# Chebyshev stage: the first hop's tiles placed between the tiles of the embeddings' similarity, and that similarity as two row tiles of 32

## The chip, the cores and the metric

The kernel runs on one core of one Trainium2 chip. Its time is the device time in microseconds of one execution. PE is TensorE (its weight loads are listed as PEld), DVE is VectorE, ACT is ScalarE, POOL is GpSimd, SP is SyncE, which here only issues DMAs.

## The reference, cut to what matters

Four graph layers run one after the other on `x` (8 batches, 1024 nodes, 64 channels) with one adjacency matrix. Each adds its result to its input and normalises the rows. The change lies in the last layer, where `lap` is that adjacency matrix:

```python
support_set = [jnp.eye(N, dtype=x.dtype), lap]
support_set.append(2.0 * lap @ support_set[-1] - support_set[-2])
apt = jax.nn.softmax(jax.nn.relu(node_embeddings @ node_embeddings.T), axis=1)
support_set.append(apt)
...
weights = jnp.einsum('nd,dkio->nkio', node_embeddings, weights_pool)
bias = node_embeddings @ bias_pool
x_g = jnp.einsum('knm,bmc->bknc', supports, x)
out = jnp.einsum('bnki,nkio->bno', x_g, weights) + bias
```

`node_embeddings` is 1024 x 16. So there are two hops over the graph (x1 = lap x, and x2 = 2 lap x1 - x), a softmax over the similarity of all pairs of nodes (`apt`), which is applied to x too, and a product with weights that depend on the node.

## The kernel before, in words

`adaptive_chebyshev` is the last of five blocks. A barrier stands ahead of it, so none of its instructions starts before the block of `causal_steps` has ended. The 1024 nodes are NT = 8 tiles of P = 128 partitions. Within the block each engine has its own instruction list, written out by hand; only semaphores order the engines against each other, and an engine never passes a waiting instruction.

PE's list before:

1. Eight transposes (L1686) turn the embeddings into `embedT` (16 partitions x 1024); ACT copies them out of PSUM (L1779).
2. **Similarity.** For each tile t: two fp32 matmuls (L1696) with 16 contracted rows, 128 columns and 512 moving columns each fill `ps_a[0]`. ACT takes the relu (L1784), DVE the row maximum (L1818), ACT the exponential (L1788) into `probs`. Then PE transposes the tile before it (8 transposes, L1703) into `ps_a[1]`, and DVE copies it to `aptT` (L1821). There is one `relu` buffer, so relu of tile t waits for the exponential of tile t-1, and the matmuls of tile t wait for relu of tile t-1.
3. **Bias.** Eight small matmuls (L1709) with 16 rows into `ps_b[0]`, copied out by DVE (L1825).
4. **Branch.** PE waits for the adjacency matrix, for x and for `k_x_rest` = 8, reads the flag `weighted` and branches (L1738, L1739). `weighted` is 0 for these inputs, so the `Else` side runs.
5. **First hop** (`apply_short`, L1734): 16 matmuls for each of 8 tiles, 128 x 128 weights of the transposed adjacency and 512 moving columns in the one-pass fp32r form. x is split into a high and a rest part, two matmuls per source tile. ACT copies x1 out twice (L1792, L1793), DVE writes the rest part of x1 (L1831, semaphore `k_x1_rest`). `ps_b` has two buffers.
6. **Second hop** (L1734 again, with `x1_parts`), then `aptT` times x (L1718), then 64 units of transposes and products with the pooled weights (L1761, L1771).

POOL makes `ident`, then, once all of x has landed, splits x into `x_parts` (L1671, L1673), tile after tile; the last one makes `k_x_rest` = 8. SP issues the embeddings, the bias pool, x in eight DMAs, the adjacency matrix and the weights, in this order.

Of the kernel before, what the change touches and what calls it, by code (L numbers as in the profile page):

```python
# [12 lines left out]
P = 128  # L13
# [1577 lines left out]
def adaptive_chebyshev(nc, bank, io, adjT_dram, weighted, x_in, x_out):  # L1591
# [6 lines left out]
    D = io["L3_gnn_node_embeddings"].shape[1]  # L1598
    ctx = ExitStack()
    with ctx:  # L1600
# [7 lines left out]
        embed = sb("k_embed", [P, NT, D])  # L1608
        embedT = sb("k_embedT", [D, N])
# [24 lines left out]
        setup = events(bank, "k_adj_loaded k_x_loaded k_e_loaded k_b_loaded k_w_loaded k_zeroed k_ident_ready k_half_ready "  # L1634
# [4 lines left out]
        def by_batch(v):  # L1639
            return v.rearrange("p (b c) -> p b c", c=C)  # L1640
# [4 lines left out]
        with nc.Block() as block:  # L1645
# [3 lines left out]
            def _(sp):  # L1649
                sp.dma_start(embed[:, :, :], io["L3_gnn_node_embeddings"].rearrange("(t p) d -> p t d", p=P)).then_inc(e["k_e_loaded"], 16)  # L1650
# [13 lines left out]
            def _(pool):  # L1664
                make_identity(pool, ident, e["k_zeroed"], e["k_ident_ready"], 0)
# [16 lines left out]
            def _(pe):  # L1682
                pe.wait_ge(e["k_ident_ready"], 1)
                pe.wait_ge(e["k_e_loaded"], 16)
                for t in range(NT):
                    mm = nc.tensor.transpose(ps_a[0][0:D, t * P:(t + 1) * P], embed[:, t, :], ident[:, :])  # L1686
                mm.then_inc(e["k_eT_ready"], 1)
                pe.wait_ge(e["k_eT_copied"], 1)

                for t in range(NT + 1):  # L1690
                    if t < NT:
                        if t >= 1:
                            pe.wait_ge(e["k_relu_ready"], t)
                        for m in range(2):
                            cols = slice(m * HN, (m + 1) * HN)
                            mm = nc.tensor.matmul(ps_a[0][:, cols], embedT[:, t * P:(t + 1) * P], embedT[:, cols], start=True, stop=True)  # L1696
                        mm.then_inc(e["k_s_ready"], 1)
                    if t >= 1:
                        pe.wait_ge(e["k_p_ready"], t)
                        if t >= 2:  # L1700
                            pe.wait_ge(e["k_pt_copied"], t - 1)
                        for s in range(NT):
                            mm = nc.tensor.transpose(ps_a[1][:, s * P:(s + 1) * P], probs[(t - 1) % 2][:, s * P:(s + 1) * P], ident[:, :])  # L1703
                        mm.then_inc(e["k_pt_ready"], 1)


                pe.wait_ge(e["k_b_loaded"], 16)
                for t in range(NT):
                    mm = nc.tensor.matmul(ps_b[0][:, t * C:(t + 1) * C], embedT[:, t * P:(t + 1) * P], pool_b[:, :], start=True, stop=True)  # L1709
                mm.then_inc(e["k_bias_ready"], 1)  # L1710

                def apply(matrixT, source, ready, copied, before):

                    for t in range(NT):
                        if before + t >= 2:
                            pe.wait_ge(*copied(t))
                        for s in range(NT):
                            mm = nc.tensor.matmul(ps_b[t % 2][:, :], matrixT[:, s, t * P:(t + 1) * P], source(s),  # L1718
                                                  start=(s == 0), stop=(s == NT - 1))
                        mm.then_inc(ready, 1)  # L1720

                pe.wait_ge(e["k_adj_loaded"], 16)
                pe.wait_ge(e["k_x_loaded"], 16 * NT)
                pe.wait_ge(e["k_bias_copied"], 1)
                pe.wait_ge(e["k_x_rest"], NT)

                def apply_short(parts, ready, before, copied):

                    for t in range(NT):
                        if before + t >= 2:  # L1730
                            pe.wait_ge(*copied(t))
                        for s in range(NT):
                            for q in range(2):
                                mm = nc.tensor.matmul(ps_b[t % 2][:, :], adjT_short[:, s, t * P:(t + 1) * P], parts[:, s, q, :],  # L1734
                                                      start=(s == 0 and q == 0), stop=(s == NT - 1 and q == 1))
                        mm.then_inc(ready, 1)

                any_weights = pe.value_load(weighted[0:1, 0:1], min_val=0, max_val=1)  # L1738
                with pe.If(any_weights == 1):  # L1739
                    apply(adjT, lambda s: g01[:, s, :, 0, :], e["k_x1_ready"], lambda t: (e["k_x1_rest"], t - 1), 0)  # L1740
                    pe.wait_ge(e["k_x1_rest"], NT)
                    apply(adjT, lambda s: g01[:, s, :, 1, :], e["k_x2_ready"], lambda t: (e["k_x2_copied"], t - 1), 0)
                with pe.Else():
                    apply_short(x_parts, e["k_x1_ready"], 0, lambda t: (e["k_x1_rest"], t - 1))
                    pe.wait_ge(e["k_x1_rest"], NT)
                    apply_short(x1_parts, e["k_x2_ready"], 0, lambda t: (e["k_x2_copied"], t - 1))
                pe.wait_ge(e["k_x2_copied"], NT)
                pe.wait_ge(e["k_pt_copied"], NT)
                apply(aptT, lambda s: g01[:, s, :, 0, :], e["k_x3_ready"], lambda t: (e["k_x3_copied"], t - 1), 0)
# [27 lines left out]
            def _(act):  # L1777
                act.wait_ge(e["k_eT_ready"], 1)
                nc.scalar.activation(embedT[:, :], ps_a[0][0:D, :], ACT.Copy).then_inc(e["k_eT_copied"], 1)  # L1779
                for t in range(NT):  # L1780
                    act.wait_ge(e["k_s_ready"], t + 1)
                    if t >= 1:
                        act.wait_ge(e["k_p_ready"], t)
                    nc.scalar.activation(relu[:, :], ps_a[0][:, :], ACT.Relu).then_inc(e["k_relu_ready"], 1)  # L1784
                    act.wait_ge(e["k_max_ready"], t + 1)
                    if t >= 2:
                        act.wait_ge(e["k_pt_ready"], t - 1)
                    nc.scalar.activation(probs[t % 2][:, :], relu[:, :], ACT.Exp, bias=row_max[:, t:t + 1],  # L1788
                                         accum_out=row_sum[:, t:t + 1]).then_inc(e["k_p_ready"], 1)
                for t in range(NT):  # L1790
                    act.wait_ge(e["k_x1_ready"], t + 1)
                    nc.scalar.activation(g01[:, t, :, 1, :], ps_b[t % 2][:, :].rearrange("p (b c) -> p b c", c=C), ACT.Copy).then_inc(e["k_x1_copied"], 1)  # L1792
                    nc.scalar.activation(x1_parts[:, t, 0, :], ps_b[t % 2][:, :], ACT.Copy).then_inc(e["k_x1_high"], 1)  # L1793
# [20 lines left out]
            @block.vector  # L1814
            def _(dve):
                for t in range(NT):
                    dve.wait_ge(e["k_relu_ready"], t + 1)
                    nc.vector.tensor_reduce(row_max[:, t:t + 1], relu[:, :], AX.X, ALU.max, negate=True).then_inc(e["k_max_ready"], 1)  # L1818
                    if t >= 1:
                        dve.wait_ge(e["k_pt_ready"], t)  # L1820
# [114 lines left out]
```

## Time and profile before

| | before |
|---|---|
| median of 3 runs | 3412.09 us (3411.65 to 3414.17) |
| the profiled execution, its own time | 3410.94 us |
| its span, first to last instruction | 3408.9 us |
| busy share of the span: PE, DVE, ACT, POOL | 83%, 73%, 58%, 54% |
| mean granted TensorE clock | 0.909 |
| first transposes of the block's embeddings | at 2978.6 us of the span |
| end of the second hop | 3101.4 us |

The shares are averages over five blocks that have nothing in common. The change touches some 95 us of the span, and only what stands there counts. The clock is given as a share of full speed: 1.00 is 2.4 GHz, 0.50 is 1.2 GHz, the engine's two levels.

### The profile page before, as it was taken

Reading aid. Unit: us, or ns where it says so; the run is one execution under the profiler, and the core shown is the slowest. Engines: PE = TensorE matmul, PEld = TensorE weight load, DVE = VectorE, ACT = ScalarE, POOL = GpSimd, SP = SyncE. Lnnn points to the kernel's source line nnn. Section 1 sums busy time; section 2 is a strip of 40 time slices with the busy share of each in tenths; the row PEclk is TensorE's granted clock in tenths of the full one; section 3 lists DMA queues with packets and bytes.
Section 4 is the critical chain, followed back from the end, with each engine's and each line's share of the span. In section 5 each row is a group of like instructions: output and inputs, shape, how many; then the busy total and the mean of one; then the engine's idle time right before and its main releaser. Section 6 shows DMA issues by size and latency. Waiting matters only on the chain. (4 is left out here: it accounts for less than half of the span.)

```text
span 3408.9 us, 64746 instructions
## 1 busy us (share of the span) xinstructions
PE 2825.8 (83%) x26735; PEld 1399.5 (41%) x26735; DVE 2488.1 (73%) x2756; ACT 1987.8 (58%) x2680; POOL 1835.6 (54%) x1396
## 2 busy tenths in 40 slices
PE   3776776776774899999998999999899839699998
PEld 2432433333332344444444444444444427555443
DVE  4595794894893788888888888888888621220898
ACT  0495694693791677787776877778677621130111
POOL 0395593693792566766667666676666533310000
PEclk7798888888886899999999999999999969869999
DMA  4000000000002202002020010202001030120000
GB/s 157 6 1 7 7 1 7 6 0 6 6 0 65 32 2 33 2 2 36 2 36 2 16 22 2 36 2 36 2 2 21 4 99 1 37 76 1 3 10 13
DMA packets 170360, 67.91 MB, mean 20 GB/s; under 512 B 155490, under 2 KB 164962, under 8 KB 170082
## 3 DMA queue, kind: packets, MB, share of 16 engines
q1 hardware_dynamic: 170082, 63.96, 8.9%
q8 instruction: 204, 3.34, 0.4%
q14 instruction: 74, 0.61, 0.1%
HBM read 49.26 MB, written 14.68 MB: 19 GB/s over the span
## 5 line engine op out<-in xcount | busy, mean ns | idle before, releaser
L1264 DVE CUSTOM_DVE_ANT_0 g_tile<-g_ps_s,g_fence 128x1024 f32<-128x1024 f32 x576 | 705.1, 1224 | 123.7 <-PE g_ps_s L971 43.6
L1276 DVE STREAM_TRANSPOSE g_turned<-g_tile 128x1024 f32<-128x1024 f32 x576 | 714.5, 1241 | 81.1 <-POOL g_tile L1228 44.9
L1228 POOL TENSOR_TENSOR g_tile<-g_tile,g_row_inv 128x1024 f32<-128x1024 f32 x360 | 684.5, 1901 | 28.2
L1101 ACT ACTIVATE g_tile<-g_tile,g_least 128x1024 f32<-128x1024 f32 x576 | 663.2, 1157 | 62.3 <-DVE g_least L1264 62.0
L647 POOL TENSOR_TENSOR h_weighted<-h_elu,h_coef 128x1024 f32<-128x1024 f32 x256 | 610.7, 2386 | 126.6 <-DVE h_elu L622 95.1
L971 PE MATMUL g_ps_s<-g_x_fold,g_query 64*128 64x512 f32 x2048 | 580.0, 645 | 41.7 <-DVE g_least L1264 40.6
L1222 POOL TENSOR_TENSOR g_row_inv<-g_row_sum,g_minus_one 128x1 f32<-128x1 f32 x576 | 315.8, 552 | 524.7 <-ACT g_tile L1101 524.4
L1002 PE MATMUL g_ps_m<-g_turned,g_x_value 32*64 32x256 f32 x16384 | 527.4, 384 | 34.2 <-ACT g_part L1163 28.8
L1002 PEld LDWEIGHTS g_ps_m<-g_turned,g_x_value 32*64 32x64 f32 x16384 | 343.0, 132 | 320.3 <-issue 272.4
L583 PE MATMUL h_ps_c<-h_hT_high,h_pick 128*128 128x512 f32 x512 | 250.4, 489 | 165.6 <-DVE h_gate_h L612 59.0
L622 DVE SCALAR_TENSOR_TENSOR h_elu<-h_ps_m,h_reluv 128x1024 f32<-128x1024 f32 x256 | 313.4, 1224 | 33.4 <-ACT h_ps_m L638 9.1
L1108 ACT ACTIVATE g_tile<-g_tile,g_row_inv 128x1024 f32<-128x1024 f32 x216 | 247.5, 1146 | 109.5 <-POOL g_row_inv L1222 108.8
L971 PEld LDWEIGHTS g_ps_s<-g_x_fold,g_query 64*128 64x128 f32 x2048 | 162.3, 188 | 298.0 <-issue 190.5
L583 PEld LDWEIGHTS h_ps_c<-h_hT_high,h_pick 128*128 128x128 f32 x512 | 106.9, 209 | 310.4 <-DVE h_gate_h L612 93.7
L1771 PE MATMUL k_ps_a<-k_pool_w,k_gT 128*128 128x512 f32 x512 | 230.3, 593 | 0.0
L584 PE MATMUL h_ps_c<-h_hT_rest,h_pick 128*128 128x512 f32 x512 | 227.3, 444 | 0.0
L1679 POOL TENSOR_TENSOR k_rstd<-k_var,k_minus_half 128x8 f32<-128x8 f32 x8 | 13.1, 1638 | 386.8 <-DVE k_var L1866 386.8
L1117 ACT ACTIVATE g_mixed<-g_ps_m 128x512 f32<-128x512 f32 x144 | 78.1, 594 | 218.6 <-PE g_ps_m L1002 218.6
L593 PE MATMUL h_ps_g<-h_weighted,h_collect 128*32 128x512 f32 x1024 | 160.1, 755 | 32.7 <-POOL h_weighted L647 32.4
L399 POOL TENSOR_TENSOR h_hT_rest<-h_hT,h_hT_high 128x1024 fp32r<-128x1024 f32 x4 | 13.0, 3256 | 229.3 <-ACT h_hT_high L479 229.3
L1771 PEld LDWEIGHTS k_ps_a<-k_pool_w,k_gT 128*128 128x128 f32 x512 | 92.4, 190 | 92.4 <-issue 92.3
L1010 PE MATMUL g_ps_m<-g_mixed,g_w_head 128*128 128x512 f32 x256 | 127.0, 618 | 1.2 <-ACT g_mixed L1117 1.2
(308 smaller groups left out, 4058.0 us busy)
## 6 DMA issues: line engine op xcount, KB each, us to landing
g_x_value<-x SPq DMA_DIRECT2D x32, 256.0 KB, 6.2
g_h_value<-g_hidden SPq DMA_DIRECT2D x32, 256.0 KB, 5.6
a_adj<-in_adj SPq DMA_DIRECT2D x8, 512.0 KB, 6.8
adjT<-a_adjT SPq DMA_DIRECT2D x8, 512.0 KB
h_adjT<-adjT SPq DMA_DIRECT2D x1, 4096.0 KB, 15.3
g_graph<-in_adj SPq DMA_DIRECT2D x1, 4096.0 KB
c_adjT<-adjT SPq DMA_DIRECT2D x1, 4096.0 KB, 12.9
k_adjT<-adjT SPq DMA_DIRECT2D x1, 4096.0 KB
```

The source lines that it names most:

```text
L583: nc.tensor.matmul(ps_c[i % 2][:, cols], pick[:, feature(i), :], hT_high[:, cols], start=True, stop=False)
L622: nc.vector.scalar_tensor_tensor(elu1[i % 2][:, :], ps_e[:, :], 1.0, reluv[i % 2][:, :], ALU.min, ALU.add).then_inc(f["h_elu_ready"], 1)
L647: nc.gpsimd.tensor_tensor(weighted[(j % 2) * QUADS + g][:, :], elu1[i % 2][:, :], coef[:, :], ALU.mult).then_inc(f["h_w_ready"], 1)
L971: mm = nc.tensor.matmul(ps_s[n % 2][:, r * HN:(r + 1) * HN], query[index(u) % 2][half, i * P:(i + 1) * P], score_rhs(u)[half, :], start=Tr ...
L1002: mm = nc.tensor.matmul(ps_m[k * C:(k + 1) * C, g, 0:NT * ROWS], value(u)[rows, m, :], turned[index(u) % 2][rows, m, :, :].rearrange("p t ...
L1101: nc.scalar.activation(tile[k][:, :], tile[k][:, :], ACT.Exp, bias=least[k][:, :], scale=-1.0, accum_out=row_sum[k][:, :]).then_inc(e["g_p ...
L1108: nc.scalar.activation(tile[k][:, :], tile[k][:, :], ACT.Copy, scale=row_inv[k][:, :]).then_inc(e["g_scaled_act"], 1)
L1222: nc.gpsimd.tensor_tensor(row_inv[k][:, :], row_sum[k][:, :], minus_one[:, :], ALU.pow).then_inc(e["g_inverted"], 1)
L1228: nc.gpsimd.tensor_tensor(tile[k][:, :], tile[k][:, :], row_inv[k][:, :].broadcast_to([P, N]), ALU.mult).then_inc(e["g_scaled_pool"], 1)
L1264: nc.vector.tensor_tensor_reduce(out=tile[k][:, :], in0=ps_s[n % 2][:, :], in1=fence[:, i, :], scale=1.0, scalar=-LOWEST, op0=ALU.add, op1 ...
L1276: nc.vector.transpose(turned[index(u) % 2][:, :, i, :], tile[n % SLOTS][:, :].rearrange("p (m n) -> p m n", n=ROWS)).then_inc(e["g_turned" ...
L1771: mm = nc.tensor.matmul(ps_a[w % 2][:, cols], gT[w % 2][:, q, :], pool_w[:, q, m * D // 2:(m + 1) * D // 2, :].rearrange("p d o -> p (d o) ...
```

## The change

**Order on PE.** The branch is taken first, right behind the transposes of the embeddings; the similarity now stands inside both of its sides. Its loop `both_hops` runs over t = 0 to 10: similarity of tile t, transposes of tile t-1, and from t = 3 = `FIRST_HOP` on also the first hop's tile t-3. The bias matmuls stand at t = 3, behind the waits for the adjacency matrix, x and `k_x_rest` = 8. ACT and DVE have the same interleaving: the copies of first-hop tile t-4 stand between relu and exponential of tile t.

**Row tiles.** The embeddings are loaded twice, into columns 0 to 15 and 32 to 47 of `embed2`, which POOL first sets to 0, so that `embedT` has 48 partitions. The two matmuls of a similarity tile take their operands from partitions 0 to 15 and from 32 to 47, at the tile positions (0, 0) and (32, 0) of the array.

```diff
-                sp.dma_start(embed[:, :, :], ...).then_inc(e["k_e_loaded"], 16)
+                sp.wait_ge(e["k_e_zeroed"], 1)
+                for m in range(2):
+                    sp.dma_start(embed2[:, :, m * QUAD:m * QUAD + D], ...).then_inc(e["k_e_loaded"], 16)
...
+                nc.gpsimd.memset(embed2[:, :, :], 0.0).then_inc(e["k_e_zeroed"], 1)
                 make_identity(pool, ident, e["k_zeroed"], e["k_ident_ready"], 0)
...
+                def similar(t):
+                    if t >= 1:
+                        pe.wait_ge(e["k_relu_ready"], t)
+                    for m in range(2):
+                        rows = slice(m * QUAD, m * QUAD + D)
+                        mm = nc.tensor.matmul(ps_a[0][:, m * HN:(m + 1) * HN], embedT[rows, t * P:(t + 1) * P],
+                                              embedT[rows, m * HN:(m + 1) * HN], start=True, stop=True, tile_position=(m * QUAD, 0))
+                    mm.then_inc(e["k_s_ready"], 1)
...
+                def both_hops(first, second):
+                    for t in range(NT + FIRST_HOP):
+                        if t < NT:
+                            similar(t)
+                        if 1 <= t <= NT:
+                            turn(t - 1)
+                        if t == FIRST_HOP:
+                            pe.wait_ge(e["k_adj_loaded"], 16)
+                            pe.wait_ge(e["k_x_loaded"], 16 * NT)
+                            pe.wait_ge(e["k_x_rest"], NT)
+                            for s in range(NT):
+                                mm = nc.tensor.matmul(ps_b[0][:, s * C:(s + 1) * C], embedT[0:D, s * P:(s + 1) * P], pool_b[:, :], start=True, stop=True)
+                            mm.then_inc(e["k_bias_ready"], 1)
+                            pe.wait_ge(e["k_bias_copied"], 1)
+                        if t >= FIRST_HOP:
+                            if t - FIRST_HOP >= 2:
+                                pe.wait_ge(e["k_x1_rest"], t - FIRST_HOP - 1)
+                            first(t - FIRST_HOP)
+                    pe.wait_ge(e["k_x1_rest"], NT)
+                    for t in range(NT):
+                        if t >= 2:
+                            pe.wait_ge(e["k_x2_copied"], t - 1)
+                        second(t)
...
+                for t in range(NT + FIRST_HOP + 1):
+                    if t < NT:
+                        act.wait_ge(e["k_s_ready"], t + 1)
...
+                        nc.scalar.activation(relu[:, :], ps_a[0][:, :], ACT.Relu).then_inc(e["k_relu_ready"], 1)
+                    w = t - FIRST_HOP - 1
+                    if w >= 0:
+                        act.wait_ge(e["k_x1_ready"], w + 1)
+                        nc.scalar.activation(g01[:, w, :, 1, :], by_batch(ps_b[w % 2][:, :]), ACT.Copy).then_inc(e["k_x1_copied"], 1)
+                        nc.scalar.activation(x1_parts[:, w, 0, :], ps_b[w % 2][:, :], ACT.Copy).then_inc(e["k_x1_high"], 1)
```

On PE, the end of the similarity and the first hop stood like this before (a row is an instruction or several alike; the L1718 rows are the side of the branch that does not run):

```order
L1696 MATMUL k_ps_a<-k_embedT 128x512 x2
L1703 MATMUL k_ps_a<-k_ident,k_probs 128x128 x16
L1709 MATMUL k_ps_b<-k_pool_b,k_embedT 128x64 x8
L1738 TENSOR_LOAD weighted
L1738 ISA x2
L1739 COMPARE_AND_BRANCH
L1718 MATMUL k_ps_b<-k_g,k_adjT 128x512 x128
L1739 UNCONDITIONAL_BRANCH
L1734 MATMUL k_ps_b<-k_x_parts,k_adjT 128x512 x256
```

All of the similarity was done ahead of the branch, and the 256 matmuls of both hops (128 for each) followed in one piece.

In the changed kernel the side that runs reads so on PE, from the third similarity tile (the row x2 behind which the bias stands is the fourth):

```order
L1702 MATMUL k_ps_a<-k_embedT 128x512 x2
L1712 MATMUL k_ps_a<-k_ident,k_probs 128x128 x8
L1702 MATMUL k_ps_a<-k_embedT 128x512 x2
L1712 MATMUL k_ps_a<-k_ident,k_probs 128x128 x8
L1742 MATMUL k_ps_b<-k_pool_b,k_embedT 128x64 x8
L1726 MATMUL k_ps_b<-k_x_parts,k_adjT 128x512 x16
L1702 MATMUL k_ps_a<-k_embedT 128x512 x2
L1712 MATMUL k_ps_a<-k_ident,k_probs 128x128 x8
L1726 MATMUL k_ps_b<-k_x_parts,k_adjT 128x512 x16
```

The last three rows come four times in all; then follow the last transposes and 176 matmuls, three tiles of the first hop and the eight of the second.

On ACT the copies of first-hop tiles (to `k_g` and `k_x_parts`) now stand ahead of an exponential:

```order
L1803 ACTIVATE k_relu<-k_ps_a 128x1024
L1807 ACTIVATE k_g<-k_ps_b 128x8x64
L1808 ACTIVATE k_x_parts<-k_ps_b 128x512
L1813 ACTIVATE k_probs,k_row_sum<-k_relu,k_row_max 128x1024
L1803 ACTIVATE k_relu<-k_ps_a 128x1024
```

Before, all eight pairs of copies stood behind the last exponential.

## Rows read from the trace of the kernel before

**Rows 1.** Chain that ended last, around the change: start us, us, what

```profile
2976.19 2.28 DMA k_embed<-in_L_gnn_node_embeddings
...
2981.57 3.79 PE k_ps_a L1696 x4
...
2990.24 1.90 PE k_ps_a L1703 x8
2992.14 3.71 PE k_ps_a L1696 x4
...
3029.48 3.62 PE k_ps_b L1709 x16
...
3033.82 4.60 issue
3038.42 31.65 PE k_ps_b L1734 x128
...
3072.03 29.36 PE k_ps_b L1734 x128
...
3102.16 55.22 PE k_ps_b L1718 x128
```

**Rows 2.** Windows: length, busy us (instructions) by engine, granted clock, DMA share, GB/s

```profile
2981.57:3033.10 51.53, 48.66 (x112) 25.32 (x112) 18.90 (x16) 18.11 (x24) 14.64 (x16) 0.50 0.51 129
3038.42:3043.40 4.98, 4.98 (x12) 3.92 (x13) 0.00 (x0) 0.00 (x0) 0.00 (x0) 0.50 0.03 7
3043.40:3070.05 26.65, 26.65 (x118) 21.72 (x116) 4.84 (x7) 7.61 (x14) 0.00 (x0) 1.00 0.00 0
```

**Rows 3.** POOL's timeline: start us, us, instruction, idle before it

```profile
2976.20 0.20 POOL L45 MEMSET k_ident<- 128x128 f32 x1 [5.47 <-POOLq L1588]
...
2989.60 0.61 POOL L1671 CAST k_x_parts<-k_g 128x512 fp32r<-128x512 f32 x1 [12.70 <-DMA k_g<-x]
...
3003.62 1.27 POOL L1673 TENSOR_TENSOR k_x_parts<-k_g,k_x_parts 128x512 fp32r<-128x512 f32 x1
```

**Rows 4.** SP's queue, timeline of its DMA issues

```profile
2976.19 0.37 SPq L1650 DMA_DIRECT2D k_embed<-in_L_gnn_node_embeddings  x1
...
2977.24 8.71 SPq L1653 DMA_DIRECT2D k_g<-x  x8
```

**Rows 5.** Windows with the DMA rate, while the adjacency matrix lands

```profile
2996.00:2999.00 3.00, 3.00 (x10) 2.15 (x10) 2.06 (x2) 1.71 (x2) 2.91 (x3) 0.50 1.02 419
...
3001.00:3003.00 2.00, 2.00 (x9) 1.57 (x8) 0.46 (x1) 1.02 (x1) 1.92 (x4) 0.50 1.19 143
```

**Rows 6.** PE's timeline in the second layer's block: a score, a product, the next score

```profile
1160.61 1.13 PE L971 MATMUL g_ps_s<-g_x_fold,g_query 64*128 64x512 f32 x4
1161.67 1.98 PE L1010 MATMUL g_ps_m<-g_mixed,g_w_head 128*128 128x512 f32 x4
1163.58 0.70 PE L971 MATMUL g_ps_s<-g_x_fold,g_query 64*128 64x512 f32 x2
```

**Rows 7.** PE's timeline where such a score ran at the low clock

```profile
1822.30 2.08 PE L971 MATMUL g_ps_s<-g_x_fold,g_query 64*128 64x512 f32 x4 [3.21 <-DVE g_least L1264]
1824.31 0.73 PE L1002 MATMUL g_ps_m<-g_turned,g_x_value 32*64 32x256 f32 x8
```

**Rows 8.** ACT's timeline, first similarity tile, from relu to the end of the exponential

```profile
2985.39 1.02 ACT L1784 ACTIVATE k_relu<-k_ps_a 128x1024 f32<-128x1024 f32 x1 [3.87 <-PE k_ps_a L1696]
...
2988.75 0.19 ACT L1788 ACTIVATION_READ_ACCUMULATOR k_probs<-k_relu,k_row_max 128x1 f32 x1
```

**Rows 9.** PE's timeline: eight such transposes at the full clock

```profile
131.83 1.09 PE L463 MATMUL h_ps_c<-h_ident,h_coef_rows 128*128 128x128 f32 x8 [1.32 <-DVE h_coef_rows L557]
```

**Rows 10.** Windows: transposes alone at the start; full matmuls, idle, and the stretch behind

```profile
4.48:12.09 7.61, 7.61 (x48) 7.37 (x48) 7.40 (x7) 2.05 (x2) 0.00 (x0) 1.00 1.03 405
...
445.86:449.20 3.34, 1.40 (x5) 0.88 (x6) 3.14 (x4) 3.02 (x4) 3.21 (x2) 1.00 0.00 0
449.40:452.60 3.20, 3.20 (x16) 1.14 (x18) 3.10 (x3) 2.95 (x3) 3.06 (x2) 0.50 0.00 0
```

More of the change, by code:

```diff
@@ L1707, in _ @@
[L1707 to L1736, printed above, removed]
+                pe.wait_ge(e["k_b_loaded"], 16)
@@ new lines, in turn, with apply @@
+                def turn(t):
+                    pe.wait_ge(e["k_p_ready"], t + 1)
+                    if t >= 1:
+                        pe.wait_ge(e["k_pt_copied"], t)
+                    for s in range(NT):
+                        mm = nc.tensor.transpose(ps_a[1][:, s * P:(s + 1) * P], probs[t % 2][:, s * P:(s + 1) * P], ident[:, :])
+                    mm.then_inc(e["k_pt_ready"], 1)
+                def apply(t, matrixT, source, ready):
+                    for s in range(NT):
+                        mm = nc.tensor.matmul(ps_b[t % 2][:, :], matrixT[:, s, t * P:(t + 1) * P], source(s),
+                                              start=(s == 0), stop=(s == NT - 1))
+                    mm.then_inc(ready, 1)
@@ new lines, in apply_short @@
+                def apply_short(t, parts, ready):
+                    for s in range(NT):
+                        for q in range(2):
+                            mm = nc.tensor.matmul(ps_b[t % 2][:, :], adjT_short[:, s, t * P:(t + 1) * P], parts[:, s, q, :],
+                                                  start=(s == 0 and q == 0), stop=(s == NT - 1 and q == 1))
+                    mm.then_inc(ready, 1)
+                def both_hops(first, second):
[8 more added lines that the diff above has]
+                            pe.wait_ge(e["k_x_rest"], NT)
+                            for s in range(NT):
+                                mm = nc.tensor.matmul(ps_b[0][:, s * C:(s + 1) * C], embedT[0:D, s * P:(s + 1) * P], pool_b[:, :], start=True, stop=True)
[7 more added lines that the diff above has]
+                    for t in range(NT):
+                        if t >= 2:
+                            pe.wait_ge(e["k_x2_copied"], t - 1)
+                        second(t)
@@ L1778, in _ @@
                 act.wait_ge(e["k_eT_ready"], 1)
[L1779 to L1793, printed above, removed]
+                nc.scalar.activation(embedT[:, :], ps_a[0][0:DEEP, :], ACT.Copy).then_inc(e["k_eT_copied"], 1)
+                for t in range(NT + FIRST_HOP + 1):
+                    if t < NT:
+                        act.wait_ge(e["k_s_ready"], t + 1)
+                        if t >= 1:
+                            act.wait_ge(e["k_p_ready"], t)
+                        nc.scalar.activation(relu[:, :], ps_a[0][:, :], ACT.Relu).then_inc(e["k_relu_ready"], 1)
[4 more added lines that the diff above has]
+                        nc.scalar.activation(x1_parts[:, w, 0, :], ps_b[w % 2][:, :], ACT.Copy).then_inc(e["k_x1_high"], 1)
+                    if t < NT:
+                        act.wait_ge(e["k_max_ready"], t + 1)
+                        if t >= 2:
+                            act.wait_ge(e["k_pt_ready"], t - 1)
+                        nc.scalar.activation(probs[t % 2][:, :], relu[:, :], ACT.Exp, bias=row_max[:, t:t + 1],
+                                             accum_out=row_sum[:, t:t + 1]).then_inc(e["k_p_ready"], 1)
@@ L1815, in _ @@
             def _(dve):
[L1816 to L1819, printed above, removed]
+                for t in range(NT + FIRST_HOP + 1):
+                    if t < NT:
+                        dve.wait_ge(e["k_relu_ready"], t + 1)
+                        nc.vector.tensor_reduce(row_max[:, t:t + 1], relu[:, :], AX.X, ALU.max, negate=True).then_inc(e["k_max_ready"], 1)
+                    if 1 <= t <= NT:
```

66 lines of the change are left out of this document (28 added, 38 removed).

## The prediction, as it was made before the result was known

> **What bounds the kernel now.** I read the chain that ended last first, since the page's shares mix five blocks. From the embeddings' DMA to the end, the chain hardly leaves PE [rows 1]: similarity and its transposes from 2981.57 us, bias, the branch, first hop from 3038.42, second hop from 3072.03, and after that work that the change does not touch. So every microsecond by which the second hop starts earlier comes off the total, if nothing behind it moves. I then asked what PE does in these 90.5 us (3072.03 - 2981.57).
>
> A similarity tile takes 3.71 us, its transposes 1.90, a period of 5.61 for eight tiles. One tile's way through relu, maximum and exponential is 3.55 us (2985.39 to 2988.75 + 0.19) [rows 8], less than the period: in this stage PE itself is the limit. The windows say why it is slow: the granted clock is 0.50, 1.2 GHz, over the whole similarity and bias, although PE is busy 48.66 of 51.53 us [rows 2]. What it does there is two thirds matmuls with 16 of 128 rows. The first hop starts at 0.50 too and stands at 1.00 from 3043.40 on [rows 2]; it takes 31.65 us where the second, with the same 128 matmuls, takes 29.36 [rows 1]. The low start costs 2.29 us, and a tile at full clock is 29.36 / 8 = 3.67.
>
> **The change, part by part.**
>
> *Row tiles.* The trace has the same form with tiles of 64 rows, in the second layer's scores: two fp32 matmuls of 512 columns, on two halves of the array, four records. At full clock the next full-array matmul starts 1.06 us after the pair (1160.61 to 1161.67) [rows 6]; the low clock gives 2.01 [rows 7]. The four full-array passes behind the pair (L1010) take 1.91 us to the next score, and four passes of the similarity take 3.71 at the low clock now. So two tiles do run side by side, and I take 2.0 us low and 1.06 full for one similarity tile. Going back into tiles costs something as well: a full-array pass of 512 columns is 55.22 / 128 = 0.43 us [rows 1], four are 1.72, and L1010's last 1.91 to the next score (1161.67 to 1163.58), so 0.19 more. The bounds of this price are 1.06 (side by side) and 1.06 + 2 x 0.43 = 1.92 (one after the other); I take the first, since the form differs only in the rows used.
>
> The Trainium skill (TensorEngine Tiling (Array Packing), Key Properties) says that changing the tiling mode drains the engine. That speaks against a change which enters and leaves the mode once for each tile; the trace's 0.19, and the 0.20 by which 1.06 exceeds 2 x 0.43, are how large it is here. By the rule alone the sign would stay open, by the rows it is 0.4 us a tile.
>
> *Start of the block.* SP's first DMA now waits for POOL's zeroing of 128 x 384; the 128 x 128 one took 0.20 [rows 3], so 0.2 to 0.6, and I take 0.45. The embeddings' DMA is issued a second time: 0.37 us on SP [rows 4], and up to about 1 us if the DMA engines' handling of its small pieces is what x waits for (x's eight DMAs of the same number of pieces each took 8.71 / 8 = 1.09 [rows 4]). Together embeddings and x come 0.8 to 1.6 late, I take 1.2. The transposes to 48 rows instead of 16 and ACT's copy keep their lengths: both depend on the columns streamed.
>
> *Branch.* From the end of the bias copy to the first hop's first matmul stand 4.60 us of issue, in which PE reads the flag and jumps [rows 1]. This is not removed but moved ahead of the first similarity tile, where nothing covers it. Similarity therefore starts at 2981.57 + 1.2 + 4.6 = 2987.4. Here the DMA engines are busy with x, so the jump's code could come later than before; bounds 0 and 2 us, I take 0, for it has a cover, below.
>
> *Tiles 0 to 3, low clock.* Similarity 0 ends at 2989.4, relu at 2990.4; similarity 1 to 2992.4; the exponential of tile 0 is out at 2989.4 + 3.6 = 2993.0 and its transposes end at 2995.0 (1.97). From there PE is never ahead: similarity 2.0 + 0.19, transposes 1.97. Similarity 2 ends at 2997.2, transposes 1 at 2999.2, similarity 3 at 3001.4, transposes 2 at 3003.4.
>
> *The new wait.* Now PE waits for x's parts. POOL began when x had landed, 2989.60, and ended at 3003.62 + 1.27 = 3004.89 [rows 3]; 1.2 later is 3006.1. The adjacency matrix is earlier: the rate falls from 419 to 143 GB/s by 3001 to 3003 [rows 5], where its long runs end and the weights' short ones begin; with the shift some 3002.5. So PE idles 2.7 us, and these 2.7 hide a late branch or slower similarity tiles up to that amount. If this wait were not there, the hop would start 2.7 earlier. Queued behind it are the bias (3.62 [rows 1]) and its copy (3033.82 - 3029.48 - 3.62 = 0.72), both bare: the first hop starts at 3006.1 + 3.66 + 0.76 = 3010.5.
>
> *First hop.* It starts at the low clock, as before. Its first tile takes 3.67 + 2.29 = 5.96, to 3016.5. Then four rounds at full clock: similarity 1.06 + 0.19, transposes 1.0 (1.09 for eight at full clock [rows 9], of which the last one's end overlaps), hop tile 3.67, together 5.9. Does another engine limit this? Relu to exponential is 3.55 from the end of a similarity; ACT's two copies of x1, 7.61 / 14 = 0.54 each [rows 2], fit beside DVE's maximum. DVE has maximum and copy, 18.90 / 8 = 2.4 a tile, and the rest part, 4.84 / 7 = 0.7 [rows 2], together 3.1. Both are under 5.9. Hop tile w waits for the rest part of tile w-2, made a round before. So 4 x 5.9 = 23.6, to 3040.1; last transposes 1.0 and three hop tiles 11.0, to 3052.1; x1's last copies and rest part as before, 3072.03 - 3070.07 = 1.96. The second hop starts at 3054.1 instead of 3072.03: **17.9 us less**.
>
> The profiled execution took 3410.94 us, so 3393.0; the median of the runs is 1.15 above that execution, so I predict 3394.2. A difference of 0.2% or 6.8 us is about what this kernel's measurement can tell from none.
>
> **Rivals.**
>
> *The clock falls between hop tiles.* After 3.34 us in which PE had worked 1.40, the granted clock was 0.50 for the next 3.20 us [rows 10]. If similarity and transposes together (2.25 us of a round of 5.9) count as little as that idle time did, each of four rounds can have such a stretch at half speed, a loss of 1.6 us each, 6.4 in all: 3400.6. Against it stands the first window of that group: 48 transposes and nothing else on PE, 7.61 us, at 1.00. So transposes hold a clock that is up, and only 1.25 us of a round is in doubt. The Trainium skill (TensorE: Matmul & The Clock Gate, Part 4) has it that transposes do not count as activity for the clock; by that rule this rival would come true, and the trace does not agree with it where the clock is already high. Chance 0.12.
>
> *The tiles run one after the other.* Similarity costs 3.75 low: tiles 0 to 3 end at 3009.4 instead of 3003.4, 3.3 behind POOL; and 0.86 more in four rounds, 3.4. Together 6.7: 3400.9. Against it, rows 6. Chance 0.07.
>
> *x's parts come later, or the jump does.* Twice the shift of x's loads is 1.2 more; a jump 4 us late would show 1.3 beyond the cover. Some 3396.5, within the range of the forecast; chance 0.12.
>
> *More than that is won.* If row tiles beside transposes already raise the clock before the first hop, its 2.29 go and the bias shortens: with x 0.4 earlier, 3390.5. The same mixture without tiles held 0.50 for 51 us. Chance 0.08.
>
> *Slower than before: the low clock stays for the whole interleaved part.* Each round is then 2.0 + 0.2 + 1.97 + 6.9 (between 16 matmuls at 4.98 / 12 = 0.42 [rows 2] and twice 3.67) = 11.1. From 3010.5: 6.9 + 44.4 + 2.0 + 20.7, and 1.96, is 3086.5, 14.4 later than before: 3426.5. It decides from 36 us at half speed on, as each costs half a microsecond of the 17.9. Against it: a hop tile at the low clock is 6.9 us of what raised the clock in 4.98 before. Chance 0.04.
>
> *The change does nothing measurable.* This needs several of the losses above at once; 0.02.
>
> **How the numbers follow.** The forecast has 0.55. Its own range is 3392 to 3397: x's shift from 0.8 to 1.6, and the rise of the clock, which took 4.98 us once and may come between 2.5 and 7 us after the start (1.2 less to 1.0 more). To hold 8 in 10 the range must take in the larger win and most of the two rivals at 3401: 3390 to 3401.5. All of these are faster by more than 0.2%: 0.94. Within 0.2%: 0.02. Slower: 0.04.
>
> **What would show the steps.** Right: an issue gap of some 4.6 us ahead of the first similarity tile; a similarity pair of 2.0 us at clock 0.50 and 1.06 at 1.00; PE idle before L1742, released by POOL, at about 3006; L1726's first tile near 6 us and rounds of 5.9; the clock at 1.00 from the first hop tile on; second hop from 3054 with 29.4 us and an unchanged rest. Wrong would be: clock rows of 0.50 inside the rounds, ACT or DVE named as releaser of L1702 or L1712 there, a similarity pair near 3.7 us, or a first hop that starts late because of DMAs and not of POOL.

## The result, and the profile after

The changed kernel takes 3392.34 us (median of five runs, 3390.47 to 3397.10), the kernel before on the same chip 3412.09 us (five runs, 3407.59 to 3414.17). The ratio is 0.9947, with a 95% interval of 0.9932 to 0.9961: some 18 us less, by the interval 13 to 23.

The profiled execution took 3390.47 us with a span of 3388.4, against 3410.94 and 3408.9 before: 20.5 us apart. 18.9 of them lie in the block. From POOL's first instruction in it to the first matmul of the second hop it took 95.8 us (2976.20 to 3072.03, [rows 3] and [rows 1]) and takes 76.9 now (2974.38 to 3051.30). Another 1.8 is that the block began earlier in this execution, behind code that is the same in both kernels; between the executions of this study its start moved between 2974.4 and 2980.9. So from here on I measure from the block's first instruction, call this stretch **the block**, and take the medians as a check.

This is the chain that ended last in the changed kernel, answering to [rows 1]; columns are start, length and what ran, all in us.

```profile
2983.31 5.63 DMA k_g<-x
...
3003.00 1.28 POOL k_x_parts L1678
...
3004.41 3.66 PE k_ps_b L1742 x16
3008.09 0.70 DVE k_bias L1846
3008.84 5.71 PE k_ps_b L1726 x16
3014.55 1.06 PE k_ps_a L1702 x4
3015.60 1.03 PE k_ps_a L1712 x8
3016.63 3.66 PE k_ps_b L1726 x16
3020.29 1.06 PE k_ps_a L1702 x4
...
3037.56 0.88 PE k_ps_a L1712 x8
3038.44 10.90 PE k_ps_b L1726 x48
```

Before, the chain hardly left PE from 2981.57 on. Now it comes in through x's DMA and POOL's splitting of x, and only then goes over to PE: bias, its copy on DVE, the first tile of the first hop in 5.71, and then the round of the change, similarity pair 1.06, transposes 1.03, hop tile 3.66. The similarity of the first four tiles is no longer on the chain.

PE's own timeline shows why. In brackets stand the idle time ahead of an instruction and what ended it; "issue" says that the engine waited for nothing that the profile shows.

```profile
2978.02 1.88 PE L1691 MATMUL k_ps_a<-k_ident,k_embed 128*48 128x128 f32 x8 [26.24 <-DMA k_embed<-in_L_gnn_node_embeddings]
2986.70 2.08 PE L1702 MATMUL k_ps_a<-k_embedT 16*128 16x512 f32 x4 [6.80 <-issue]
...
2994.32 2.08 PE L1702 MATMUL k_ps_a<-k_embedT 16*128 16x512 f32 x4
2996.33 1.97 PE L1712 MATMUL k_ps_a<-k_ident,k_probs 128*128 128x128 f32 x8
2998.23 2.08 PE L1702 MATMUL k_ps_a<-k_embedT 16*128 16x512 f32 x4
...
3004.41 3.64 PE L1742 MATMUL k_ps_b<-k_pool_b,k_embedT 16*128 16x64 f32 x16 [2.20 <-POOL k_x_parts L1678]
3008.84 5.71 PE L1726 MATMUL k_ps_b<-k_x_parts,k_adjT 128*128 128x512 f32 x16 [0.78 <-DVE k_bias L1846]
...
3037.40 1.04 PE L1712 MATMUL k_ps_a<-k_ident,k_probs 128*128 128x128 f32 x8
...
3051.30 29.35 PE L1726 MATMUL k_ps_b<-k_x_parts,k_adjT 128*128 128x512 f32 x128 [1.97 <-DVE k_x_parts L1854]
```

From one similarity to the next pass 3.91 us (2994.32 to 2998.23), where [rows 1] had 5.61. PE then waits 2.20 us for POOL. The second hop is as long as it was: 29.35 here, 29.36 in [rows 1].

POOL's timeline, answering to [rows 3]: the new zeroing, the first and the last instruction of the splitting.

```profile
2974.38 0.42 POOL L1669 MEMSET k_embed<- 128x384 f32 x1 [5.47 <-POOLq L1588]
...
2989.00 0.61 POOL L1676 CAST k_x_parts<-k_g 128x512 fp32r<-128x512 f32 x1 [13.57 <-DMA k_g<-x]
...
3003.00 1.27 POOL L1678 TENSOR_TENSOR k_x_parts<-k_g,k_x_parts 128x512 fp32r<-128x512 f32 x1
```

The splitting began 14.62 us into the block (2989.00 - 2974.38), and 13.40 before: 1.22 later, where the prediction had 1.2. The last rows are windows, answering to [rows 2]: length, then busy us and instructions of PE, PEld, DVE, ACT, POOL, then granted clock, DMA share, GB/s. They are the similarity of tiles 0 to 3, the first hop tile in two pieces, and the four interleaved rounds.

```profile
2986.70:3002.10 15.40, 13.83 (x40) 6.72 (x40) 6.61 (x6) 7.82 (x10) 12.54 (x14) 0.50 1.06 321
3008.84:3012.70 3.86, 3.86 (x9) 3.09 (x10) 0.00 (x0) 0.00 (x0) 0.00 (x0) 0.50 0.00 0
3012.70:3014.48 1.78, 1.78 (x9) 1.18 (x8) 0.00 (x0) 0.00 (x0) 0.00 (x0) 1.00 0.00 0
3014.48:3037.40 22.92, 22.92 (x114) 16.35 (x114) 11.79 (x12) 12.99 (x20) 0.00 (x0) 1.00 0.00 1
```

The clock is 0.50 (1.2 GHz) ahead of the first hop, rises inside its first tile, and stays at 1.00 (2.4 GHz) through all four rounds. PE is busy without a break in them, 22.92 of 22.92 us, with DVE busy 11.79 and ACT 12.99: neither engine holds PE up.

### The profile page after: what moved, and what is told of

The parts are those of the page before. It is cut to its first block and busy times, and to the rows that moved or that the text cites. A ratio compares the mean times of both kernels' runs of the same rounds, so it can differ in the third digit from the quotient of the medians.

```text
span 3388.4 us, 64748 instructions
## 1 busy us (share of the span) xinstructions
PE 2793.6 (82%) x26735; PEld 1382.5 (41%) x26735; DVE 2487.7 (73%) x2756; ACT 1986.8 (59%) x2680; POOL 1833.5 (54%) x1397
## 5 line engine op out<-in xcount | busy, mean ns | idle before, releaser
L584 PE MATMUL h_ps_c<-h_hT_rest,h_pick 128*128 128x512 f32 x512 | 219.9, 430 | 0.0
L1900 DVE TENSOR_TENSOR k_probs<-k_ps_a,k_embed 128x1024 f32<-128x1024 f32 x64 | 78.1, 1221 | 68.1 <-PE k_ps_a L1789 68.0
```

## The experiments

**One half at a time.** The first pair takes the change apart. Without row tiles, the interleaving alone:

```
-                                              embedT[rows, ...], ..., tile_position=(m * QUAD, 0))
+                                              embedT[0:D, ...], start=True, stop=True)
```

> The interleaved order as in the changed kernel, the similarity as full-width passes instead of row tiles. The measure is the block: from POOL's first instruction in it to the first matmul of the second hop, 95.8 us before, 76.9 in the changed kernel. Theory (the two halves each give some 12 to 13 us and overlap in part): a similarity tile costs 3.71 us at the low clock instead of 2.0, so tiles 0 to 3 end 3.9 us behind the end of POOL's split of x, and four rounds at full clock cost 0.5 more each, 2.0: block 82.8, 13 us less than before, about 3399 us. Rival (the row tiles alone make the gain, the order is worth little): block above 91. Second rival (passes with 16 of 128 rows let the clock fall inside the rounds): granted clock 0.50 between first-hop tiles and rounds well above 6.3 us.

Measured: block 84.7 us; 3402.10 us (median of 8), ratio to the kernel before 0.9973 (0.9963 to 0.9984). PE's timeline, from the last transposes ahead of the bias on, and two rounds:

```profile
3012.12 1.97 PE L1711 MATMUL k_ps_a<-k_ident,k_probs 128*128 128x128 f32 x8
3014.02 3.67 PE L1741 MATMUL k_ps_b<-k_pool_b,k_embedT 16*128 16x64 f32 x16
...
3024.71 1.98 PE L1701 MATMUL k_ps_a<-k_embedT 16*128 16x512 f32 x4
3026.62 1.09 PE L1711 MATMUL k_ps_a<-k_ident,k_probs 128*128 128x128 f32 x8
...
3031.32 1.98 PE L1701 MATMUL k_ps_a<-k_embedT 16*128 16x512 f32 x4
```

The bias starts 33.83 us into the block, as expected, with no wait for POOL. A round is 6.6 us (3024.71 to 3031.32; 6.58 over all four), 0.84 more than with tiles, since an undivided pair costs 1.91 (3024.71 to 3026.62) where the tiled one costs 1.06. I had expected 0.5 more. Over four rounds that is 1.4 of the 1.9 us by which the block is longer than expected (82.8); the first tile of the first hop, 6.23 (3018.48 to 3024.71) and not 5.64, is the rest.

The other half: the order of before, with the tiles.

```
-                            cols = slice(m * HN, (m + 1) * HN)
-                            mm = nc.tensor.matmul(ps_a[0][:, cols], embedT[:, t * P:(t + 1) * P], embedT[:, cols], ...)
+                            cols, rows = slice(m * HN, (m + 1) * HN), slice(m * QUAD, m * QUAD + D)
+                            mm = nc.tensor.matmul(ps_a[0][:, cols], embedT[rows, t * P:(t + 1) * P], embedT[rows, cols],
+                                                  ..., tile_position=(m * QUAD, 0))
```

> The order of before, only the row tiles, with the embeddings loaded twice. Theory: PE's period in the similarity falls from 5.61 to 3.91 us, which the way through relu, maximum and exponential (3.6) still allows; eight tiles save 1.7 each, 13.6, less 1.2 for the later start: block 83.4 us, 12.4 less than before, about 3400 us. Rival (the order alone makes the gain, another engine limits the shorter period): block above 91.

Measured: block 84.3 us; 3400.51 us (median of 6), ratio 0.9968 (0.9956 to 0.9981). PE's timeline, one period and the end of the branch:

```profile
2995.34 2.08 PE L1700 MATMUL k_ps_a<-k_embedT 16*128 16x512 f32 x4
2997.35 1.97 PE L1708 MATMUL k_ps_a<-k_ident,k_probs 128*128 128x128 f32 x8
2999.25 2.08 PE L1700 MATMUL k_ps_a<-k_embedT 16*128 16x512 f32 x4
...
3027.37 7.92 PE L1739 MATMUL k_ps_b<-k_x_parts,k_adjT 128*128 128x512 f32 x21 [5.10 <-issue]
```

The period is 3.91 instead of 5.61, for all eight tiles. So the block is 11.1 us shorter by the interleaving alone and 11.5 by the tiles alone, and 18.9 by both: 3.7 less than the sum. The later start of 1.2 is in both halves and so counts twice in the sum, which makes the overlap of the two gains 4.9. The rows show two parts of it. A tile saves 1.70 at the low clock (3.71 - 2.01) but only 0.84 at the full one, and four of the eight now run at the full clock, 4 x 0.86 = 3.4. And PE waits 2.20 for POOL only with both. Together 5.6; the difference to 4.9 is of the size by which the first hop's first tile varies (6.23 in the first half, 5.64 in the changed kernel).

**Is the branch covered, is the bias bare?** Two kernels move what PE does ahead of the similarity. In the first the 16 bias matmuls stand ahead of the branch, and DVE's copy of them ahead of its loop:

```
                 pe.wait_ge(e["k_b_loaded"], 16)
+                for s in range(NT):
+                    mm = nc.tensor.matmul(ps_b[0][:, s * C:(s + 1) * C], embedT[0:D, s * P:(s + 1) * P], pool_b[:, :], ...)
+                mm.then_inc(e["k_bias_ready"], 1)
...
-                            for s in range(NT):
-                                mm = nc.tensor.matmul(ps_b[0][:, s * C:(s + 1) * C], ...)
```

> The changed kernel with the eight bias products and their copy ahead of the branch instead of behind the wait for x's parts. Theory (the wait for POOL's split of x sets the start of the first hop, and bias and copy, 3.66 + 0.77 us, are bare behind it; PE works off the bias while its sequencer jumps): the first hop starts right after POOL's last instruction, block 72.5 us, 4.4 less than the changed kernel, with up to 1.2 either way from when the clock rises. Rival (the jump waits for the bias): similarity starts 3 us later, PE comes behind POOL by 1 us, block 73.6. Rival (the start is set by PE's own work and not by POOL): no gain, 76.9.

Measured: block 74.2 us; 3390.58 us (median of 5), ratio 0.9930 (0.9917 to 0.9944). PE's timeline:

```profile
2986.78 3.67 PE L1696 MATMUL k_ps_b<-k_pool_b,k_embedT 16*128 16x64 f32 x16 [1.11 <-ACT k_embedT L1797]
2991.92 2.08 PE L1705 MATMUL k_ps_a<-k_embedT 16*128 16x512 f32 x4 [1.47 <-issue]
...
3011.38 6.18 PE L1729 MATMUL k_ps_b<-k_x_parts,k_adjT 128*128 128x512 f32 x16 [3.96 <-POOL k_x_parts L1678]
```

The bias runs while PE's queue reads the flag and jumps: the idle time ahead of the similarity falls from 6.80 to 1.47, and the similarity starts 11.8 us into the block, not later than in the changed kernel (12.3). PE then waits 3.96 for POOL instead of 2.20, since the bias is out of the way. From the end of POOL's splitting to the second hop pass 43.18 us instead of 47.03, 3.85 less where 4.4 had been expected; the first tile of the hop was 0.47 longer here (6.11 against 5.64). The block itself is 2.7 shorter and not 4.4, since x also landed later in this execution and POOL's splitting ended 31.0 us into the block instead of 29.9.

In the second kernel the branch comes first, ahead of the transposes of the embeddings:

```
                 def both_hops(first, second):

+                    pe.wait_ge(e["k_ident_ready"], 1)
+                    pe.wait_ge(e["k_e_loaded"], 32)
...
+                    pe.wait_ge(e["k_b_loaded"], 16)
                     for t in range(NT + FIRST_HOP):
```

> The changed kernel with the branch taken at the very start of the block, while PE waits for the embeddings anyway. Theory (the later jump is covered by the wait for POOL's split of x): similarity starts 4.7 us earlier, PE idles some 7 us instead of 2.2 ahead of the bias, block unchanged at 76.9 within 1.2 us of clock phase. Rival (the jump lies on the path): block 4.7 us shorter, 72.2.

Measured: block 78.0 us; 3393.69 us (median of 5), ratio 0.9949 (0.9935 to 0.9962): the changed kernel's time. PE's timeline:

```profile
2984.37 1.22 PE L1695 MATMUL k_ps_a<-k_embedT 16*128 16x512 f32 x1 [1.11 <-ACT k_embedT L1797]
...
3007.40 3.64 PE L1742 MATMUL k_ps_b<-k_pool_b,k_embedT 16*128 16x64 f32 x16 [6.05 <-POOL k_x_parts L1678]
```

The similarity starts 4.5 us earlier in the block, and PE idles 3.85 us longer ahead of the bias. The 1.1 us by which the block is longer are mostly POOL's splitting, which ended 30.7 us into it instead of 29.9, and the first tile, 5.92 instead of 5.64. A shorter way into the similarity is worth nothing as long as POOL ends last: this shows that the branch is covered.

**Does the short work between hop tiles cost the clock?** The rival with the largest price said so. Three kernels repeat work in the four rounds; their outputs stay as they are. The first issues the eight transposes three times:

```
-                    for s in range(NT):
+                    for s in range(NT * (3 if 3 <= t <= 6 else 1)):
+                        s = s % NT
```

> The changed kernel with the transposes of tiles 3 to 6 done three times each, so that in each of the four rounds 24 transposes stand between the similarity pair and the first-hop tile. The output is the same. It asks what keeps the clock up in a round. Theory (transposes hold a clock that is up): granted clock 1.00 in all rounds, a round 5.75 + 16 x 0.11 = 7.5 us, block 7 us longer than the changed kernel. Rival (transposes do not count for the clock): 3.9 us of a round would then count as quiet, and a fall to 0.50 would show in the rounds, with rounds of 9 us and more.

Measured: 3398.21 us (one run), block 84.2 us, 7.3 more than in the changed kernel. Window over its four rounds:

```profile
3015.60:3045.50 29.90, 29.90 (x177) 23.34 (x177) 12.17 (x12) 12.98 (x20) 0.00 (x0) 1.00 0.00 1
```

The second issues the similarity pair three times:

```
-                    for m in range(2):
+                    for m in range(2) if t < 4 else (0, 1, 0, 1, 0, 1):
```

> The changed kernel with the similarity pair of tiles 4 to 7 computed three times each, so that in each of the four rounds 2.8 us of row-tiled passes with 16 rows stand ahead of the transposes. The output is the same. Theory (such passes count hardly more than idle time, as in the similarity before, which stayed at 0.50 for 51 us): the clock falls to 0.50 in at least one of the rounds, those rounds last 9 us or more, the others 5.75 + 2 x 0.86 = 7.5. Rival (what counts is that PE is busy): 1.00 throughout, all rounds 7.5.

Measured: 3404.05 us (one run), block 84.2 us. Window over its rounds:

```profile
3021.51:3051.26 29.75, 29.75 (x146) 19.42 (x146) 11.80 (x12) 12.99 (x20) 0.00 (x0) 1.00 0.00 1
```

Both stay at 1.00, at rounds of 7.5 us with 3.7 to 3.8 us of other work between two hop tiles. (Their blocks are equally long; the 5.8 us between their times are the block's start, at 2975.16 and at 2980.91.) My theory that the 16-row passes would lose the clock fell at this size. So the third goes further, to seven pairs, with an unchanged copy of the changed kernel beside it on the same chip:

```
+                    for m in range(2) if t < 4 else (0, 1) * 7:
```

> The changed kernel with the similarity pair of tiles 4 to 7 computed seven times each, so that 6.2 us of row-tiled passes with 16 rows stand in one piece in each of the four rounds. The output is the same. Three times did not make the clock fall. Theory (such passes do not count, three times was too short a piece): the clock falls to 0.50 in every round, rounds well above 11 us. Rival (they hold a clock that is up, although the full-width form did not raise it before): 1.00 throughout, all rounds 5.75 + 6 x 0.86 = 10.9, block 97.5.

> The changed kernel once more, as the kernel to compare the next one with on the same chip. Theory: block 76.9 us within 1.2, about 18 us less than before in the time. It also tells how far the start of the block drifts from execution to execution for reasons outside it.

The copy took 3394.54 us (median of 5), ratio 0.9948 (0.9934 to 0.9961), block 77.6. With seven pairs: 3428.27 us (one run), slower than the kernel before (3410.83 on this chip), block 111.0 us. Windows from the first round into the second:

```profile
3017.37:3023.10 5.73, 5.73 (x29) 2.60 (x28) 0.00 (x0) 0.00 (x0) 0.00 (x0) 1.00 0.00 0
3023.20:3026.50 3.30, 3.30 (x14) 2.43 (x11) 1.40 (x2) 2.15 (x4) 0.00 (x0) 0.50 0.00 0
3026.60:3033.40 6.80, 6.80 (x31) 4.06 (x31) 1.45 (x2) 0.99 (x2) 0.00 (x0) 1.00 0.00 1
3033.50:3043.60 10.10, 10.10 (x30) 5.87 (x27) 2.95 (x3) 3.24 (x5) 0.00 (x0) 0.50 0.01 2
```

PE is busy all the time, and in both rounds the clock falls in the course of the 16-row passes and comes back in the hop tile. The four rounds take 12.5, 15.8, 14.1 and 14.1 us; at a clock of 1.00 the passes alone would make them 5.73 + 6 x 0.86 = 10.9 (0.86 is what a repeated pair added above, (7.44 - 5.73) / 2). So a fall of the clock inside the rounds, on which the slower rival rests, is real, and the changed kernel, with 1.06 us of such passes in a round, does not reach it. Three pairs in a row kept the clock up, seven did not; nothing in between was run.

**The new wait.** POOL waits for all eight of x's loads before it splits the first. Here each load has an event of its own:

```
-                pool.wait_ge(e["k_x_loaded"], 16 * NT)
                 for t in range(NT):

+                    pool.wait_ge(e[f"k_x{t}"], 16)
```

> The changed kernel with a semaphore for each of x's eight loads, so that POOL splits a tile of x as soon as it has landed instead of waiting for all eight. Theory (the wait of 2.2 us ahead of the bias is POOL's): the split ends near 22.5 us into the block instead of 29.9, the adjacency matrix lands by 26.3, and PE is not ready before 27.8, so the idle time ahead of the bias goes and the block is 74.7 us, 2.2 less. Rival (the adjacency matrix lands later than its rate suggests and takes the place of that wait): no gain, PE's wait ahead of the bias stays, released by a DMA.

Measured: block 74.9 us; 3389.76 us (median of 5), ratio 0.9939 (0.9926 to 0.9953). PE's timeline at the bias:

```profile
3003.51 3.67 PE L1743 MATMUL k_ps_b<-k_pool_b,k_embedT 16*128 16x64 f32 x16 [0.30 <-DMA k_adjT<-adjT]
```

The splitting ends 20.9 us into the block instead of 29.9, and the wait of 2.20 shrinks to 0.30, which the adjacency matrix's DMA ends, 27.8 us into the block where 26.3 had been expected.

**Together.** All three edits in one kernel, and then the bias and the loads' events without moving the branch:

> All three edits on top of the changed kernel: branch at the start of the block, bias and its copy ahead of the similarity, x split tile by tile. Theory (with POOL early, PE's own list sets the start of the first hop, and the jump and the bias now count): embeddings copied at 6.6 us into the block, bias 3.7, four low-clock tiles 17.8, so the first hop starts near 28.3 us instead of 34.5, block 70.8, 6 us less than the changed kernel, 24 less than before, about 3386 us. Rival (the adjacency matrix at 26.3 or later takes over): block 72 or more, PE waiting for a DMA ahead of the first hop.

> The changed kernel with bias and its copy ahead of the similarity and x split tile by tile; the branch stays where the changed kernel has it. Theory (PE works off the bias under the jump, nothing waits for POOL, and the jump after the embeddings costs less than one at the start, where it delayed the last transpose of the embeddings): first hop from 27.8 us into the block, block 70.4, 1.5 less than with all three edits, 6.5 less than the changed kernel. Rival (the adjacency matrix lands at 27.8 or later and takes over): PE waits for that DMA, block 71 to 73.

All three: block 71.9 us, 3389.71 us (median of 5), ratio 0.9935 (0.9922 to 0.9949). Expected was 70.8. PE's timeline shows what came in its place:

```profile
2983.87 1.66 PE L1728 MATMUL k_ps_a<-k_ident,k_embed 128*48 128x128 f32 x7 [27.32 <-DMA k_embed<-in_L_gnn_node_embeddings]
2988.50 0.37 PE L1728 MATMUL k_ps_a<-k_ident,k_embed 128*48 128x128 f32 x1 [2.96 <-issue]
```

The last of eight transposes of the embeddings runs 2.96 us late, with nothing to wait for but its own issue, and everything behind it is late too: the copy of the embeddings ended 10.8 us into the block and not 6.6. That the block is only 1.1 us over the forecast comes from a second miss, the other way: the four tiles at the low clock took 15.5 us (2993.03 to 3008.55) and not 17.8. The kernel with only the branch moved has the same lateness in small, 0.26 us of issue ahead of the second pass of its first similarity pair. With the branch left where the change has it:

```profile
2981.11 3.67 PE L1696 MATMUL k_ps_b<-k_pool_b,k_embedT 16*128 16x64 f32 x16 [1.11 <-ACT k_embedT L1798]
2986.39 2.08 PE L1705 MATMUL k_ps_a<-k_embedT 16*128 16x512 f32 x4 [1.62 <-issue]
...
3001.57 5.05 PE L1729 MATMUL k_ps_b<-k_x_parts,k_adjT 128*128 128x512 f32 x16
...
3043.37 29.35 PE L1729 MATMUL k_ps_b<-k_x_parts,k_adjT 128*128 128x512 f32 x128 [1.97 <-DVE k_x_parts L1854]
```

Block 68.9 us, 3386.84 us (median of 5, 3382.40 to 3390.28), ratio 0.9933 (0.9920 to 0.9947). No wait for POOL or a DMA is left between the embeddings and the second hop, and the first hop's first tile follows the transposes directly. This is the shortest block of all: 27 us less than before, 8.6 less than the changed kernel's copy on the same chip (77.6), by the medians 7.7. The first hop starts 27.1 us into the block and not 34.3 as in the copy; another 1.4 of the 8.6 is its first tile, 4.98 here and 6.42 there, which none of the edits aimed at. By time this kernel cannot be told from the one with the bias first (ratio 0.9930) or from the one with all three edits (0.9935). Of the kernels with a single edit, too, only the blocks say which is shorter; their medians lie too close together to order them.

## Why the prediction came out as it did

The forecast was 3394.2 us, the measured median 3392.34. The block came out 18.9 us shorter, 17.9 had been worked out; in the copy of the changed kernel it was 18.3. By its steps, in us from the block's first instruction:

- **Row tiles: as predicted.** 2.01 at the low clock (2994.32 to 2996.33) and 1.06 at the full one were forecast as 2.0 and 1.06. The 64-row form of [rows 6, 7] gave the right price for 32 rows. The rival in which the tiles run one after the other is out, and without tiles the pair costs 1.91. The 0.19 charged for going back into tiles was misread: the pair without tiles, which never leaves the full array, costs the same 0.19 beyond four passes (1.91 against 1.72). So these 0.19 show no price of changing the mode.
- **Start of the block: as predicted, with luck in the second digit.** Zeroing 0.42 (0.45 taken), x's parts 1.22 late (1.2 taken). In other kernels with the same loads and the same wait the splitting began 13.9 to 15.7 us into the block, 0.5 to 2.3 later than before.
- **The branch: the size missed.** I took it over at 4.60 from [rows 1], with nothing added. From the end of the embeddings' copy (2980.95) to the first similarity stand 5.75 us (2986.70), and 5.39 to 5.73 in the six other executions with nothing queued between: 1.15 too little. Both bounds, 0 and 2, held it; I took the end that the cover made cheap. It cost nothing because PE was to wait for POOL afterwards, and did: 2.20 instead of 2.7, since the 0.19 a tile charged for the mode, which did not come, made up part of the late branch. That the branch is covered is shown by the kernel that takes it earlier and gains nothing.
- **The new wait: as predicted.** The splitting ended at 29.89, forecast 29.9, and PE's wait was ended by POOL, not by the adjacency matrix. With x's loads waited for one by one it is gone.
- **Bias and copy bare: as predicted,** the first hop at 34.46 (34.3). Moving the bias takes 3.85 us off what follows POOL.
- **First hop: each term a little long.** First tile 5.64 (5.96), since the clock rose 3.86 us after its start and not 4.98 as in [rows 2], which is luck: in the copy the tile took 6.42; rounds 22.92 / 4 = 5.73 (5.9), as I had charged 0.19 for going back into tiles where the round shows next to nothing beyond 1.06 + 1.03 + 3.66 = 5.75; the rest 13.90 (13.96). These 1.1 us, less 0.2 at the start of the hop, are the difference between 17.9 and 18.9.
- **The clock: as predicted; the reason given was tested in part.** It stood at 1.00 through the rounds. Transposes were not seen to lower it: 48 of them alone, 7.61 us, ran at 1.00 in [rows 10], and 24 a round, 2.6 us of 7.5, did so here. By the Trainium skill (TensorE: Matmul & The Clock Gate, Part 4), transposes do not count as activity for the clock; the first of these rows disagrees with that. The 24 a round cannot tell, as 2.8 us of 16-row passes kept the clock up just as well. What was in doubt, the 16-row passes, does lower it when it gets long: seven pairs in a row bring 0.50 into the rounds. The chance of 0.04 for a slower kernel rested on something that happens: seven pairs in a row bring it about, one pair and three did not.

The rival "more than that is won" had its gain from a clock that rises before the first hop; it did not (0.50 to 3012.70). Its 3390.5 also leaves 1.0 us for a shorter bias without a working. The extra microsecond came in small pieces.

Where the 1.15 us of the jump lie, the traces show. PE's sequencer read the flag in 0.31 us both times; its record of the branch itself lasted 3.63 us before and 4.99 in the changed kernel, 4.32 to 4.97 in the eight other executions that jump at the same place, 3.93 and 3.80 in the two that jump at the block's start, and 3.35 in the kernel with tiles only, which jumps where the one before does. These are the windows over the two branches, before and changed:

```profile
3034.74:3038.36 3.62, 0.00 (x0) 0.00 (x0) 0.00 (x0) 0.00 (x0) 0.00 (x0) 0.50 0.02 5
2981.66:2986.64 4.98, 0.00 (x0) 0.00 (x0) 0.00 (x0) 0.00 (x0) 0.00 (x0) 0.50 1.26 207
```

In each of them one DMA packet of 16 KB of the kind "instruction" moved, from 3035.67 for 1.19 us and from 2983.72 for 1.27, and PE's first matmul followed 1.56 and 1.71 us behind it. The late transpose fits this too: such a packet moved from 2985.78 to 2987.08, and the transpose started 1.42 us behind it; with only the branch moved, the late pass started 1.40 behind one. So PE's instructions seem to have come late, not its data. The DMA engines carry x where the jump is longer (share 1.26 against 0.02), but no run changed the DMA load alone, so that this is the cause stays unproven.

Left open is why the first hop's first tile takes 4.98 us in one execution and 6.48 in another: the clock rises at a different time after the tile's start, and no experiment aimed at that.

## What to carry to other kernels

Work that keeps one engine busy at a low clock can go between stretches that run at the high one, where it costs about half (1.06 us against 2.01), as long as each piece is short beside them; read the granted clock inside the rounds, and lengthen the piece on purpose once, to learn how far away the fall is. When work moves ahead in a queue, look for what arrives last at the new place: here POOL's splitting of x took over, so a branch that came out 1.15 us longer cost nothing, a branch taken earlier gained nothing, and only the bias moved under the branch and the loads waited for one by one brought more. Price an instruction form from the same form elsewhere in the same trace, at the clock that it will run at; here that was exact to 0.01 us for the pair, and wrong by 0.19 where a difference between two such forms was put down to a cause without a run.

## What the runs showed of the hardware

- PE's read of a flag with the jump behind it lets queued matmuls run on: 3.67 us of bias left only 1.47 and 1.62 us of issue bare, out of 5.75. I had not expected it to cover that well.
- Straight behind a jump at the block's start an instruction came 2.96 us late with its data there, at the end of a group of eight, 1.42 us behind a 16 KB instruction packet of the DMA queues. The branch itself lasted 3.35 and 3.63 us with idle DMA engines and 4.32 to 4.99 beside x's loads.
- Two fp32 matmuls of 16 rows in row tiles cost 1.06 us at the full clock and 2.01 at the low one, against 1.91 and 3.71 undivided.
- A clock of 1.00 fell to 0.50 with PE busy in every microsecond, 5.73 of 5.73 and 3.30 of 3.30 in the windows above, when it ran seven such pairs in a row, and stayed at 1.00 with three: a full busy row says nothing about the clock.
